# Second cross-attention of a fused transformer block: merges moved into the first two bunches of a slot, and the output bias as three bf16 rows

## The chip, the cores and the metric

The kernel is one program on one core of a Trainium2 chip. Its engines are TensorE (PE; PEld is its weight load), VectorE (DVE), ScalarE (ACT), GpSimd (POOL) and SyncE (SP), each with its own queue of instructions that runs in order and waits on semaphores. The metric is the device time of one execution in microseconds (us), the median of several runs.

## The reference

Input x is 32 sequences of 128 rows by 128 channels, ctx is 32 sequences of 120 rows. Four sublayers follow each other, each added to x:

```python
x = x + L0_xattn(layernorm(x), ctx)      # differential attention, 16 heads
x = x + L0_ffn(layernorm(x))             # causal attention, then 8 experts (top 2), layernorm
x = x + L1_xattn(layernorm(x), ctx)      # the stage that is changed
x = x + L1_ffn(layernorm(x))             # 4 layers of 4 experts (top 2)

def L1_xattn(query, key, value, Wq, bq, Wk, bk, Wv, bv, Wo, bo):
    Q, K, V = query @ Wq + bq, key @ Wk + bk, value @ Wv + bv      # 16 heads of 8
    attn = softmax(Q K^T / sqrt(8))
    return (attn V) @ Wo + bo
```

What ends the second sublayer belongs to the changed stage too: the outputs of the two experts of a row are fetched, weighted, added to H (the input of the experts), normalised and added to x. This is called the merge.

## The kernel before, in words

Five programs run one after the other, each with its own block of five engine queues. Three of them are the function `attention`. The changed one is its third use, with the tag xa1 (in the profile its tiles are called xa_...), from about 879 us to 1180 us of the span. It has N = 16 work items n of nb = 2 sequences each, and is a software pipeline that is written out by hand: every engine loops over slots p from FIRST = -6 to LAST, and in slot p works on items of different ages. No scheduler reorders anything.

In slot p PE does four bunches, numbered rnd = 0 to 3. A bunch holds the scores of item p+1 for its maxima (L945, into the two banks of psA), the scores of item p (L975, into psB) and the subtraction of the maxima (L984). Between the bunches stand the other products: after bunch 0 a transpose of maxima (L1027) and the source of item p+2 (L914), after bunch 1 the projections of item p+2 (L927, L928), after bunch 2 its value rows, after bunch 3 the output projection of item p-1 (L1089 and L1090 in `project_out`). A bunch's two L945 wait until DVE has read the two psA banks of the bunch ahead (semaphore a_free):

```python
after(pe, a_free, 8 * n + 2 * rnd + a - 1)
```

DVE reads them in `head_max` (L684, two reductions for each bunch, one of each bank). Between these four readings DVE does: after the first, `head_split` (L707, which needs ACT's copy hiT of the transposed maxima), `tail_att` and `tail_stats`; after the second, `shifts` (L674), `head_stats` and `tail_att`; after the third, `tail_attT` (L736).

The merges of item p+6 are DVE's in the same slots, p = -6 to 9. `merge_first` (L826) computes zm = ya0 * w0 + H and `merge_second` (L834) zm = ya1 * w1 + zm, two scalar_tensor_tensor instructions of 128x128 each, both inputs in SBUF; the statistics of zm follow in `merge_second` (L655, L659). Before the change `merge_first` stands after the second `tail_att`, ahead of the third reading, and `merge_second` after `tail_attT`, ahead of the fourth.

POOL in slot p: two `queries` (L474, of item p+1; the second waits for the last bunch of slot p-1), `merge_add` (L433, L434, of item p+4, waits for ACT's merge_norm), `rstds` (L443, L445), four indirect DMAs of `gather` (L425, of item p+7), two `keys` (L465, of item p+2, which wait for ACT's copy QK of the projections, L539 and L540). The two `queries` of the next slot follow the `keys` at once where nothing holds them. `merge_first` waits for the gathered rows and for merge_add of item p+4; `gather` waits for an older `merge_second`. Before item 0 reaches PE, the slots -6 to -1 are paced by POOL's gathers.

The bias: `project_out` writes the output bias into psT by a matmul of one row of ones with one row of bo in float32 (L1089), and adds the projection onto it (L1090), for each of the two sequences.

Of the kernel before, what the change touches and what calls it, by code (L numbers as in the profile page):

```python
# [15 lines left out]
BF16 = mybir.dt.bfloat16  # L16
F32R = mybir.dt.float32r
I32 = mybir.dt.int32
ALU = mybir.AluOpType
# [3 lines left out]
P = 128  # L23
# [11 lines left out]
def after(eng, sem, value):  # L35

    if not isinstance(value, int) or value > 0:
        eng.wait_ge(sem, value)


def apart(nc, env):


    nc.vector.memset(env.scratch[:, :], 0.0)
# [36 lines left out]
def attention(nc, env, tag, NB, S, NS, causal, diff, norm, d):  # L81
# [10 lines left out]
    prep, route, merge = d.get("prep"), d.get("route"), d.get("merge")  # L92
    JJ = 8 if diff else 4
    SCALE = 1.0 / float(P // NS) ** 0.5
    X, H, ident = env.X, env.H, env.ident
# [3 lines left out]
    with ExitStack() as ctx:  # L99
        def sb(name, shape, dt=F32):  # L100
            return ctx.enter_context(nc.sbuf_tensor(f"{tag}_{name}", shape, dt))

        def ps(name, shape):
            return ctx.enter_context(nc.psum_tensor(f"{tag}_{name}", shape, F32))
# [3 lines left out]
        def sem(name):  # L108
            sems.append(ctx.enter_context(nc.semaphore(f"{tag}_{name}")))
            return sems[-1]  # L110
# [28 lines left out]
        if causal:  # L139
            srcT = sb("srcT", [P, 2, QW])  # L140
            cm = sb("cm", [P, 2, 4, P], BF16)
            part_of = sb("part_of", [P, 4, P], BF16)
            z = sb("z", [P, 3, nb, P])
            gb = sb("gb", [P, 2, P])
        else:
            srcT = sb("srcT", [P, 2, QW + KW])
            xn = sb("xn", [P, 2, nb, P])
            cx = sb("cx", [P, 3, nb, P])
            qkb = sb("qkb", [P, 2])
            bv = sb("bv", [P, 1])  # L150
            bo = sb("bo", [P, P])
            if not diff:
                one = sb("one", [1, P])
        if prep:
            raw = sb("raw", [P, 2, BANK])
            parts = sb("parts", [P, 2, 2, BANK], F32R)
# [42 lines left out]
        psT = ps("psT", [P, BANK])  # L199

        w_in = sem("w_in")
        c_in = sem("c_in")
# [78 lines left out]
        n_c = 2 + (3 if causal else 0)  # L281
# [5 lines left out]
        def has(n):  # L287
            return 0 <= n < N
# [5 lines left out]
        def group(n, last):  # L294

            for q, slots in enumerate(GROUPS if route else ()):
                if n == slots[-1] or (not last and n in slots):
                    return q
            return None

        def norms(p):
            return any(has(n) for n, _ in normed(p))
# [346 lines left out]
        def _(dve):  # L649
            chain = Chain(dve, dve_chain)  # L650

            def statistics(p, at, parts, last):
                r = (p - FIRST) % 2
                for k in range(nb):
                    mm = nc.vector.bn_stats(stats[:, at + k, :], parts[k])  # L655
                chain.link(mm)
                apart(nc, env)
                for k in range(nb):
                    mm = nc.vector.bn_aggr(mv[:, r, at + k, :], stats[:, at + k, :])  # L659
                if last:  # L660
                    mm.then_inc(stats_ready, 1)
# [78 lines left out]
            def tail_add(n):  # L740
                dve.wait_ge(y_ready, n + 1)
                y = psT[:, 0:QW].rearrange("t (b c) -> t b c", b=nb)
                mine = slice(nb * n, nb * n + nb)
                if causal:
                    dve.wait_ge(xn_ready, n + 1)
                    after(dve, h_done, n - 2)
                    base, to = H[:, mine, :], z[:, n % 3, :, :]
                else:
                    if diff:
                        dve.wait_ge(bo_added, n + 1)  # L750
                    base = to = X[:, mine, :]
                nc.vector.tensor_tensor(to, base, y, ALU.add).then_inc(x_done, 1)

            def tail_stats(n):
                p = n + 2
                dve.wait_ge(x_done, n + 1)
                apart(nc, env)
                statistics(p, TAILN, [z[:, n % 3, k, :] if causal else X[:, nb * n + k, :] for k in range(nb)],
                           not has(p + 4) and not (merge and has(p + 6)))
# [21 lines left out]
            def route_first(q):  # L781
                dve.wait_ge(lg_ready, GROUPS[q][-1] + 1)
                route_choice(q, lg, m1, k1)
# [37 lines left out]
            def merge_first(n):  # L821
                dve.wait_ge(y_in[n % 2], 64 * (n // 2 + 1))
                after(dve, x_merged, n - 1)
                for k in range(nb):
                    b = nb * n + k
                    mm = nc.vector.scalar_tensor_tensor(zm[:, n % 2, k, :], ya[:, n % 2, k, 0, :], env.wab[:, 0, b:b + 1], H[:, b, :],  # L826
                                                        ALU.mult, ALU.add)
                mm.then_inc(y_first, 1)

            def merge_second(n):  # L830
                dve.wait_ge(y_first, n + 1)
                for k in range(nb):
                    b = nb * n + k
                    mm = nc.vector.scalar_tensor_tensor(zm[:, n % 2, k, :], ya[:, n % 2, k, 1, :], env.wab[:, 1, b:b + 1],  # L834
                                                        zm[:, n % 2, k, :], ALU.mult, ALU.add)
                mm.then_inc(y_merged, 1)
                dve.wait_ge(y_merged, n + 1)
                apart(nc, env)
                statistics(n - 6, MERGEN, [zm[:, n % 2, k, :] for k in range(nb)], True)

            if not causal and not diff:
                nc.vector.memset(one[:, :], 1.0)
            nc.vector.memset(nM[:, :, :] if diff else M[:, :, :], 0.0)
            chain.link(nc.vector.memset(mv[:, :, :, :], 1.0))
            dve.wait_ge(w_in, 16 * n_w)
# [16 lines left out]
            for p in range(FIRST, LAST):  # L862
                if diff and has(p - 2):
                    tail_add(p - 2)
                if has(p + 1):
                    head_max(p + 1, 0)
                if has(p) and not diff:
                    head_split(p, 1)
                if has(p - 1):
                    tail_att(p - 1, 0)  # L870
                if norm and has(p - 2):
                    tail_stats(p - 2)
                if group(p - 5, True) is not None:
                    route_second(group(p - 5, True))
                if has(p + 1):
                    head_max(p + 1, 1)
                    if diff:
                        head_split(p + 1, 0)
                if p > FIRST and norms(p - 1):
                    shifts(p - 1)  # L880
                if has(p + 4):
                    head_stats(p + 4)
                if has(p - 1):
                    tail_att(p - 1, 1)
                if merge and has(p + 6):
                    merge_first(p + 6)
                if group(p - 5, True) is not None:
                    route_count(group(p - 5, True))
                if has(p + 1):
                    head_max(p + 1, 2)  # L890
                if has(p - 1):
                    tail_attT(p - 1)
                if route and has(p - 4):
                    route_read(p - 4)
                if merge and has(p + 6):
                    merge_second(p + 6)
                if has(p + 1):
                    head_max(p + 1, 3)
                    head_split(p + 1, 1 if diff else 0)
                if group(p - 5, True) is not None:  # L900
                    route_place(group(p - 5, True))
                if not diff and has(p - 1):
                    tail_add(p - 1)
                if group(p - 4, True) is not None:
                    route_first(group(p - 4, True))

        @block.tensor
        def _(pe):
# [173 lines left out]
            def project_out(n):  # L1082
                pe.wait_ge(attT_ready, n + 1)
                if route:
                    after(pe, lg_ready, n - 2)
                biased = not causal and not diff
                for k in range(nb):
                    if biased:
                        nc.tensor.matmul(psT[:, P * k:P * k + P], one[:, :], bo[0:1, :], start=True, stop=False)  # L1089
                    mm = nc.tensor.matmul(psT[:, P * k:P * k + P], attT[:, P * k:P * k + P], wT[:, 3, :],  # L1090
                                          start=not biased, stop=True)
                mm.then_inc(y_ready, 1)
# [5 lines left out]
            for p in range(-2, LAST):  # L1098
# [31 lines left out]
                if has(p - 1):  # L1130
                    project_out(p - 1)
# [1017 lines left out]
```

## Time and profile before

| | us |
|---|---|
| median of 3 runs (2010.63 to 2013.52) | 2012.13 |
| profiled execution, its own time | 2016.66 |
| its span in the profile | 2014.9 |
| changed stage, first DVE row to last output projection | 879.1 to 1179 |
| PE busy over the span | 1829.9 (91%) |
| DVE, ACT, POOL busy | 1343.9, 1320.6, 917.6 |

A row of the timeline gives start, duration, engine, line, operation, out<-in with shapes, and xN where N neighbouring instructions are merged; the duration is then that from the first start to the last end. A bracket at its end is the idle time of the engine ahead of it and who ended it. A float32 matmul of PE stands as two records (x2). PEclk is the granted clock of TensorE as a share of full speed, so 1.00 is 2.4 GHz and 0.50 is 1.2 GHz; between them is a mean over a stretch with both.

### The profile page before, as it was taken

How to read it: one execution, taken by the hardware profiler on the slowest of the kernel's cores; microseconds unless marked ns; L12 is line 12 of the kernel's file. 1: busy time of each engine (PE TensorE's matmuls, PEld its weight loads, DVE VectorE, ACT ScalarE, POOL GpSimd, SP SyncE). 2: the span in 40 equal slices, each digit the busy share in tenths (PEclk: the TensorE clock that was granted, in tenths of full speed). 3: DMA queues.
4: the chain of work that ended last, by engine and by line, in shares of the span. 5: the costliest groups of instructions: out<-in, count | busy, mean ns of one | idle time of the engine just before them, and what ended most of it. 6: DMA issues, size and time to landing. Idle time of an engine off the chain costs nothing. (4 is left out here: it accounts for less than half of the span.)

```text
span 2014.9 us, 42070 instructions
## 1 busy us (share of the span) xinstructions
PE 1829.9 (91%) x14576; PEld 1324.8 (66%) x14576; DVE 1343.9 (67%) x3749; ACT 1320.6 (66%) x2556; POOL 917.6 (46%) x1146
## 2 busy tenths in 40 slices
PE   6999999699999269935999969999999999999998
PEld 3555555366666158822666647888888888888886
DVE  3787777446776357745877636677777777777775
ACT  2666666335555168822666637888888888888886
POOL 3667444144676700037776414543454345433432
PEclk9999999779999579965889969999999999999999
DMA  4443210000000157721010012211321122111222
GB/s 124 143 137 128 91 71 31 23 1 2 13 19 22 37 197 246 245 70 34 25 29 18 2 37 71 64 43 43 64 64 43 43 64 64 43 43 43 53 53 63
DMA packets 148386, 131.22 MB, mean 65 GB/s; under 512 B 79313, under 2 KB 105297, under 8 KB 145233
## 3 DMA queue, kind: packets, MB, share of 16 engines
q1 hardware_dynamic: 144080, 120.14, 20.3%
q0 software_dynamic: 4096, 8.40, 1.4%
q8 instruction: 119, 1.95, 0.4%
q14 instruction: 91, 0.74, 0.2%
HBM read 88.91 MB, written 39.62 MB: 64 GB/s over the span
## 5 line engine op out<-in xcount | busy, mean ns | idle before, releaser
L1565 DVE TENSOR_TENSOR m_hp<-m_psR,m_hp 128x512 fp32r<-128x512 f32 x512 | 345.4, 686 | 177.2 <-ACT m_psR L1466 175.3
L1465 ACT ACTIVATE m_hp<-m_psR,m_b1f 128x512 fp32r<-128x512 f32 x512 | 355.0, 693 | 139.9 <-PE m_psR L1692 130.3
L1466 ACT ACTIVATE m_psR<-m_psR,m_b1f 128x512 f32<-128x512 f32 x512 | 337.6, 659 | 0.0
L563 ACT ACTIVATE xa_E<-xa_psB 120x512 f32<-120x512 f32 x384 | 208.5, 595 | 160.9 <-PE xa_psB L984 160.9
L684 DVE TENSOR_REDUCE xa_M<-xa_psA 128x4 f32<-128x480 f32 x384 | 234.0, 650 | 96.2 <-PE xa_psA L945 93.0
L1376 POOL TENSOR_TENSOR m_yT<-m_yT,m_yg 128x512 f32<-128x512 f32 x96 | 124.1, 1293 | 318.9 <-DVE m_yg L1578 318.9
L945 PE MATMUL xa_psA<-xa_Kbd,xa_QK 32*128 32x480 f32 x768 | 234.5, 659 | 16.7 <-DVE xa_M L684 8.9
L975 PE MATMUL xa_psB<-xa_Qbd,xa_QK 32*120 32x512 f32 x768 | 230.2, 663 | 0.0
L1690 PE MATMUL m_psR<-m_xe,m_ws 128*128 128x512 f32 x512 | 211.8, 414 | 3.2 <-DVE m_hp L1565 2.9
L1692 PE MATMUL m_psR<-m_xe,m_ws 128*128 128x512 f32 x512 | 203.9, 398 | 0.0
L1691 PE MATMUL m_psR<-m_xe,m_ws 128*128 128x512 f32 x512 | 202.4, 395 | 0.0
L1690 PE MATMUL m_psY<-m_hp,m_ws 128*128 128x512 f32 x512 | 202.0, 395 | 0.0
L1692 PE MATMUL m_psY<-m_hp,m_ws 128*128 128x512 f32 x512 | 201.6, 394 | 0.0
L1691 PE MATMUL m_psY<-m_hp,m_ws 128*128 128x512 f32 x512 | 201.4, 393 | 0.0
L465 POOL TENSOR_TENSOR xa_Kbd<-xa_QK,xa_mask 128x480 f32<-128x480 f32 x96 | 93.0, 990 | 170.8 <-ACT xa_QK L540 170.6
L425 POOL DMA_INDIRECT xa_ya<-rows,pos x64 | 62.3, 974 | 202.4 <-DMA xa_gm<-in_m_g 184.8
L984 PEld LDWEIGHTS xa_psB<-xa_nMT,xa_selm 32*120 32x120 bf16 x1536 | 86.8, 133 | 100.1 <-issue 88.6
L563 ACT ACTIVATE sa_E<-sa_psB 128x512 f32<-128x512 f32 x128 | 69.5, 595 | 87.7 <-PE sa_psB L984 87.7
L1013 PE MATMUL xa_psO<-xa_E,xa_Va 120*32 120x256 f32 (+1 forms) x2048 | 126.5, 343 | 0.0
L684 DVE TENSOR_REDUCE sa_M<-sa_psA 128x4 f32<-128x512 f32 x128 | 82.3, 684 | 62.3 <-PE sa_psA L957 61.3
L1690 PEld LDWEIGHTS m_psR<-m_xe,m_ws 128*128 128x128 f32 x512 | 96.9, 189 | 24.2 <-DVE m_hp L1565 4.6
L1691 PEld LDWEIGHTS m_psY<-m_hp,m_ws 128*128 128x128 f32 x512 | 96.6, 189 | 23.8
(280 smaller groups left out, 4243.1 us busy)
## 6 DMA issues: line engine op xcount, KB each, us to landing
m_gs<-m_gd SPq DMA_DIRECT2D x128, 256.0 KB, 3.7
m_ws<-parts SPq DMA_DIRECT2D x23, 1028.0 KB, 6.1
rows<-xa_blank SPq DMA_DIRECT2D x71, 256.0 KB
parts<-xa_parts SPq DMA_DIRECT2D x16, 512.0 KB, 2.9
m_raw<-in_m_w SPq DMA_DIRECT2D x32, 256.0 KB, 4.2
m_xin<-rows SPq DMA_DIRECT2D x23, 256.0 KB, 2.8
rows<-m_yr SPq DMA_DIRECT2D x23, 256.0 KB, 2.5
xa_raw<-in_m_w SPq DMA_DIRECT2D x16, 256.0 KB, 3.6
```

The costliest lines, as they stand in the source:

```text
L563: nc.scalar.activation(E[0:S, 2 * (rnd % 2) + a, :], psB[0:S, a, :], ACT.Exp).then_inc(e_ready, 1)
L684: nc.vector.tensor_reduce(M[:, rnd // 2, step * r:step * r + 4], psA[:, a, 0:4 * S].rearrange("t (j s) -> t j s", j=4), AX.X, ALU.max, neg ...
L945: mm = nc.tensor.matmul(psA[:, a, 0:4 * S], QK[mine, n % 3, o:o + P], Kbd[mine, n % 2, k, :, :], start=True, stop=not causal)
L975: nc.tensor.matmul(psB[0:S, a, :], QK[mine, n % 3, o:o + S], Qbd[mine, n % 2, k, :, :], start=True, stop=False)
L1013: mm = nc.tensor.matmul(psO[QUAD * j:QUAD * j + QUAD, k, o:o + w], Va[0:S, n % 3, h, :], E[0:S, 2 * (rnd % 2) + a, w * i:w * i + w], start ...
L1376: tt(yT[:, k % 2, :], yT[:, k % 2, :], yg[:, e % 2, :], ALU.add).then_inc(y_summed, 1)
L1465: nc.scalar.activation(hp[:, g % 2, HI, f, :], psR[:, f, :], GELU, bias=bias)
L1466: nc.scalar.activation(psR[:, f, :], psR[:, f, :], GELU, bias=bias).then_inc(h_ready, 1)
L1565: nc.vector.tensor_tensor(hp[:, g % 2, LO, f, :], psR[:, f, :], hp[:, g % 2, HI, f, :], ALU.subtract).then_inc(hlo_ready, 1)
L1690: nc.tensor.matmul(out, stationary(HI), moving(HI), start=start, stop=False)
L1691: nc.tensor.matmul(out, stationary(LO), moving(HI), start=False, stop=False)
L1692: return nc.tensor.matmul(out, stationary(HI), moving(LO), start=False, stop=stop)
```

## The change

It does two things, both in the stage xa1 alone. `merge_first` moves on DVE from after the second `tail_att` to after `tail_stats`, that is from ahead of the third reading of psA to ahead of the second; `merge_second` with the statistics of zm moves from ahead of the fourth reading to ahead of the third. And the output bias is split at the start of the stage into three bf16 rows whose sum is the float32 bias to within bf16's third remainder (rows3, worked out by eleven new small DVE instructions, each waiting for the last); the matmul that puts the bias into psT is then one of 3 rows in bf16 with a [3, 128] tile of ones.

```diff
-                one = sb("one", [1, P])
+                one = sb("one", [3, P], BF16)
+                rows3 = sb("rows3", [3, P], BF16)
+                part = sb("part", [3, P], BF16)
+                left = sb("left", [3, P])
+                which = sb("which", [3, P])
...
                 nc.vector.memset(one[:, :], 1.0)
+                dve.wait_ge(c_in, 16 * n_c)
+                tt = nc.vector.tensor_tensor
+                chain.link(nc.vector.tensor_copy(left[:, :], bo[0:3, :]))
+                for q in range(3):
+                    chain.link(nc.vector.tensor_copy(part[:, :], left[:, :]))
+                    if q:
+                        chain.link(nc.vector.scalar_tensor_tensor(which[:, :], part[:, :], ident[0:3, q:q + 1], which[:, :],
+                                                                  ALU.mult, ALU.add))
+                    else:
+                        chain.link(nc.vector.tensor_scalar(which[:, :], part[:, :], ident[0:3, 0:1], None, ALU.mult))
+                    chain.link(tt(left[:, :], left[:, :], part[:, :], ALU.subtract))
+                chain.link(nc.vector.tensor_copy(rows3[:, :], which[:, :]))
...
                 if norm and has(p - 2):
                     tail_stats(p - 2)
+                if merge and has(p + 6):
+                    merge_first(p + 6)
...
                 if has(p - 1):
                     tail_att(p - 1, 1)
                 if merge and has(p + 6):
-                    merge_first(p + 6)
+                    merge_second(p + 6)
...
                 if route and has(p - 4):
                     route_read(p - 4)
-                if merge and has(p + 6):
-                    merge_second(p + 6)
...
-                        nc.tensor.matmul(psT[:, P * k:P * k + P], one[:, :], bo[0:1, :], start=True, stop=False)
+                        nc.tensor.matmul(psT[:, P * k:P * k + P], one[:, :], rows3[:, :], start=True, stop=False)
```

DVE's queue in a full slot (2 to 9) of the kernel before, from `head_split` to the fourth reading; L684 are the readings of psA, L826 and L834 the two parts of the merge:

```order
L707 SCALAR_TENSOR_TENSOR xa_nMT<-xa_hiT,xa_mask,xa_psT 128x128
...
L684 TENSOR_REDUCE xa_M<-xa_psA 128x4 x2
...
L719 TENSOR_TENSOR xa_att<-xa_psO,xa_rec 128x128
L826 SCALAR_TENSOR_TENSOR xa_zm<-xa_ya,wab,H 128x128 x2
L684 TENSOR_REDUCE xa_M<-xa_psA 128x4 x2
L736 TENSOR_SCALAR xa_attT<-xa_psT,xa_bv 128x256
L834 SCALAR_TENSOR_TENSOR xa_zm<-xa_ya,wab,xa_zm 128x128 x2
L44 MEMSET scratch 128x1
L655 BN_STATS xa_stats<-xa_zm 128x6 x2
L44 MEMSET scratch 128x1
L659 BN_AGGR xa_mv<-xa_stats 128x2 x2
L684 TENSOR_REDUCE xa_M<-xa_psA 128x4 x2
```

The same stretch of the changed kernel, whose lines are five higher up to L856 (the readings are L689, the merges L831 and L839):

```order
L712 SCALAR_TENSOR_TENSOR xa_nMT<-xa_hiT,xa_mask,xa_psT 128x128
...
L831 SCALAR_TENSOR_TENSOR xa_zm<-xa_ya,wab,H 128x128 x2
L689 TENSOR_REDUCE xa_M<-xa_psA 128x4 x2
...
L724 TENSOR_TENSOR xa_att<-xa_psO,xa_rec 128x128
L839 SCALAR_TENSOR_TENSOR xa_zm<-xa_ya,wab,xa_zm 128x128 x2
L44 MEMSET scratch 128x1
L660 BN_STATS xa_stats<-xa_zm 128x6 x2
L44 MEMSET scratch 128x1
L664 BN_AGGR xa_mv<-xa_stats 128x2 x2
L689 TENSOR_REDUCE xa_M<-xa_psA 128x4 x2
L741 TENSOR_SCALAR xa_attT<-xa_psT,xa_bv 128x256
L689 TENSOR_REDUCE xa_M<-xa_psA 128x4 x2
```

Between `head_split` and the third reading there stood L826 alone; now L831 and L839 with its statistics stand there, and nothing but L741 between the third and the fourth.

PE's queue keeps its order; around the output projection it reads now (L1106 is the bias, three rows `rows3` with the ones; before it was L1089 with xa_bo):

```order
L1027 MATMUL xa_psS<-ident,xa_M 128x128
L1013 MATMUL xa_psO<-xa_E,xa_Va 32x128 x8
L1032 MATMUL xa_psO<-ident,xa_OTs 128x128 x4
L1089 MATMUL xa_psT<-xa_bo,xa_one 128x128
L1090 MATMUL xa_psT<-xa_wT,xa_attT 128x128
L1089 MATMUL xa_psT<-xa_bo,xa_one 128x128
L1090 MATMUL xa_psT<-xa_wT,xa_attT 128x128
```

became

```order
L1044 MATMUL xa_psS<-ident,xa_M 128x128
L1030 MATMUL xa_psO<-xa_E,xa_Va 32x128 x8
L1049 MATMUL xa_psO<-ident,xa_OTs 128x128 x4
L1106 MATMUL xa_psT<-xa_rows,xa_one 128x128
L1107 MATMUL xa_psT<-xa_wT,xa_attT 128x128
L1106 MATMUL xa_psT<-xa_rows,xa_one 128x128
L1107 MATMUL xa_psT<-xa_wT,xa_attT 128x128
```

Nothing moved there; the instruction that is replaced is the same one twice a slot.

## Rows read from the trace of the kernel before

**Rows 1.** Timeline of PE: first matmul of slots 1, 10 and 11.
```profile
960.68 0.64 PE L945 MATMUL xa_psA<-xa_Kbd,xa_QK 32*128 32x480 f32 x1 [0.32 <-DVE xa_M L684]
...
1096.89 0.67 PE L945 MATMUL xa_psA<-xa_Kbd,xa_QK 32*128 32x480 f32 x2
...
1109.80 0.67 PE L945 MATMUL xa_psA<-xa_Kbd,xa_QK 32*128 32x480 f32 x2
```

**Rows 2.** Timeline of PE: first matmul of slots 0, 2 and 6.
```profile
946.02 1.64 PE L945 MATMUL xa_psA<-xa_Kbd,xa_QK 32*128 32x480 f32 x2 [4.46 <-DVE xa_M L684]
...
975.77 1.63 PE L945 MATMUL xa_psA<-xa_Kbd,xa_QK 32*128 32x480 f32 x2 [1.53 <-DVE xa_M L684]
...
1036.03 1.64 PE L945 MATMUL xa_psA<-xa_Kbd,xa_QK 32*128 32x480 f32 x2 [0.72 <-DVE xa_M L684]
```

**Rows 3.** Busy time by stretch of 1 us: PE, PEld, DVE, ACT, POOL, PEclk, DMA, GB/s.
```profile
975.00:976.00 1.00, 0.23 (x1) 0.26 (x2) 1.00 (x4) 0.00 (x0) 0.92 (x3) 0.50 0.00 0
985.00:986.00 1.00, 1.00 (x7) 0.86 (x5) 0.60 (x5) 0.00 (x0) 0.00 (x0) 0.90 0.00 0
1009.00:1010.00 1.00, 1.00 (x20) 0.62 (x17) 0.51 (x1) 0.93 (x2) 0.81 (x2) 0.54 0.00 0
1012.00:1013.00 1.00, 1.00 (x16) 0.43 (x8) 0.42 (x5) 0.39 (x1) 0.91 (x1) 0.75 0.59 180
1036.00:1037.00 1.00, 0.97 (x5) 0.79 (x8) 0.96 (x4) 0.00 (x0) 0.92 (x3) 0.70 0.00 0
1043.00:1044.00 1.00, 1.00 (x28) 0.67 (x22) 0.73 (x2) 0.40 (x1) 0.20 (x1) 0.89 0.27 77
```

**Rows 4.** Timeline of DVE in slot 5.
```profile
1024.87 0.35 DVE L707 SCALAR_TENSOR_TENSOR xa_nMT<-xa_hiT,xa_mask,xa_psT 128x128 bf16<-128x128 bf16 x1 [0.28 <-ACT xa_hiT L557]
...
1028.99 0.60 DVE L826 SCALAR_TENSOR_TENSOR xa_zm<-xa_ya,wab,H 128x128 f32<-128x128 f32 x2
1029.51 1.22 DVE L684 TENSOR_REDUCE xa_M<-xa_psA 128x4 f32<-128x480 f32 x2
...
1031.24 3.29 DVE L834 SCALAR_TENSOR_TENSOR xa_zm<-xa_ya,wab,xa_zm 128x128 f32<-128x128 f32 x2
...
1035.26 1.19 DVE L684 TENSOR_REDUCE xa_M<-xa_psA 128x4 f32<-128x480 f32 x2
```

**Rows 5.** Timeline of POOL, end of slot 5 and start of slot 6.
```profile
1030.19 1.94 POOL L465 TENSOR_TENSOR xa_Kbd<-xa_QK,xa_mask 128x480 f32<-128x480 f32 x2
1032.08 2.03 POOL L474 TENSOR_TENSOR xa_Qbd<-xa_QK,xa_mask 128x512 f32<-128x512 f32 x2
```

**Rows 6.** Timeline of PE: fourth bunch of slot 5.
```profile
1030.73 0.71 PE L945 MATMUL xa_psA<-xa_Kbd,xa_QK 32*128 32x480 f32 x2
```

**Rows 7.** Timeline of DVE: the merge of slot -2, POOL in its gathers.
```profile
924.19 0.62 DVE L834 SCALAR_TENSOR_TENSOR xa_zm<-xa_ya,wab,xa_zm 128x128 f32<-128x128 f32 x2
```

**Rows 8.** Timeline of DVE in slot 9: head_split.
```profile
1085.78 0.35 DVE L707 SCALAR_TENSOR_TENSOR xa_nMT<-xa_hiT,xa_mask,xa_psT 128x128 bf16<-128x128 bf16 x1 [0.28 <-ACT xa_hiT L557]
```

**Rows 9.** Timeline of POOL in slot 9: keys.
```profile
1089.95 2.13 POOL L465 TENSOR_TENSOR xa_Kbd<-xa_QK,xa_mask 128x480 f32<-128x480 f32 x2 [3.85 <-ACT xa_QK L540]
```

**Rows 10.** Timeline of DVE in slot -1: merge_second.
```profile
939.06 5.47 DVE L834 SCALAR_TENSOR_TENSOR xa_zm<-xa_ya,wab,xa_zm 128x128 f32<-128x128 f32 x2
```

**Rows 11.** Timeline of POOL in the same slot: queries of item 0.
```profile
941.67 2.03 POOL L474 TENSOR_TENSOR xa_Qbd<-xa_QK,xa_mask 128x512 f32<-128x512 f32 x2
```

**Rows 12.** Timeline of PE: one output projection at full clock.
```profile
1108.14 0.48 PE L1089 MATMUL xa_psT<-xa_bo,xa_one 1*128 1x128 f32 x2
1108.55 0.49 PE L1090 MATMUL xa_psT<-xa_wT,xa_attT 128*128 128x128 f32 x2
```

**Rows 13.** Timeline of PE in the first cross-attention: a bf16 matmul of 128 columns.
```profile
208.53 0.22 PE L1025 MATMUL xa_psS<-identb,xa_nM 128*128 128x128 bf16 x1
208.68 0.67 PE L945 MATMUL xa_psA<-xa_Kbd,xa_QK 32*128 32x480 f32 x2
```

**Rows 14.** Timeline of DVE: its first gathered rows in the stage.
```profile
892.98 0.61 DVE L826 SCALAR_TENSOR_TENSOR xa_zm<-xa_ya,wab,H 128x128 f32<-128x128 f32 x2 [5.23 <-DMA xa_ya<-rows,pos]
```

## Prediction

> **What bounds the kernel now.** I read first where the slots of the changed stage begin on PE, then PE's waits inside it, then the granted clock by the microsecond, and last DVE and POOL side by side in one slot. Slot 10 has no merge and lasts 1109.80 - 1096.89 = 12.91 us [rows 1]; no wait stands ahead of its first matmul or the next slot's, so I take it that this is PE's own work at 2.4 GHz. The nine slots 1 to 9, with merges, last 1096.89 - 960.68 = 136.2 us [rows 1], 20.0 more than nine times 12.91. The reader is to see what these 20 us are. PE waits for DVE's fourth reading at the start of slots, 1.53 us ahead of slot 2 and 0.72 ahead of slot 6, and 4.46 in the filling of the pipeline [rows 2]. After such a wait the clock falls to 1.2 GHz: from the wait to 985.2, that is 9.4 us from PE's return at 975.77; from 1009.1 to 1012.5, 3.4 us; from 1036.4 to 1043.2, 6.8 us [rows 3]. (Where a stretch of 1 us shows 0.90, a fifth of it was at 0.50.) Half of each is lost: 4.7, 1.7 and 3.4 us, 3.3 in the mean. The clock costs more than the waits.
>
> Why DVE is late: in slot 5 `merge_second` takes 3.29 us from 1031.24, where the same pair takes 0.62 when POOL is in its gathers [rows 4, 7]. Beside it POOL does two keys from 1030.19 and two queries until 1034.11 [rows 5]; DVE's pair ends at 1034.53. An instruction of DVE with two inputs in SBUF stands still while POOL's tensor_tensor instructions follow each other without a gap.
>
> By the Trainium skill (SBUF — State Buffer, "The single rule" and its consequences) these two share a port pair, and who issues first holds it "for the whole instruction". By that sentence alone L834 would have waited for one keys instruction, under 1 us; the trace shows it waiting for all that stood behind it too.
>
> **The moved merges.** What decides is DVE's chain from `head_split` to the third reading. `head_split` is set by PE and ACT (it waits 0.28 us for ACT), and from there DVE has no idle row until the third reading in slot 5 [rows 4]: 1024.87 to 1029.51, 4.64 us, in which L826 is 0.52 (1028.99 to 1029.51). PE's fourth bunch comes at 1030.73 [rows 6], 5.86 us after `head_split`, exactly when the third reading ends (4.64 + 1.22 = 5.86). There is no slack. The change keeps L826 in this chain (earlier) and adds `merge_second` with its statistics: the pair 0.62, then 1035.26 - 1034.53 = 0.73 from its end to the next reading [rows 4, 7], together 1.35. Unhindered, the third reading ends 7.21 us after `head_split`, and the fourth bunch's second bank is 1.35 us late, its first some 0.8 (the reading of one bank earlier). That is so in each of the slots 2 to 9; in slot 1, which has no `tail_stats`, I take 0.65. In exchange the fourth reading has only L741 ahead of it, and PE's wait at the start of slots goes. That wait was 0.72 where it occurred; the new one is longer and in every slot.
>
> Does the moved L834 still meet POOL? At full clock keys of slot 5 start at 1030.19, straight after the gathers, and L834 would stand at 1024.87 + 4.64 = 1029.51 to 1030.13, and earlier against POOL by what the bias gives: it passes, closely. But after a stall the clock falls, PE reaches `head_split` later, and POOL's keys are then not held by the gathers but by ACT's QK. In slot 9 that distance is 1089.95 - 1085.78 = 4.17 us from `head_split` [rows 8, 9]. So keys start 4.17 and L834 is due 4.64 after `head_split`: it falls into the first keys instruction. POOL goes on without a gap through both keys (1.93) and the first query (1.04, of 2.03 for two); the second query waits for PE's fourth bunch, which waits for DVE, so there DVE gets in. L834 is released 4.17 + 2.97 = 7.14 after `head_split`, needs about 0.42 (1034.11 to 1034.53), 0.73 of statistics and 1.22 for the reading: 9.5 us [rows 4, 5]. PE is then 9.5 - 5.86 = 3.64 us late, and with such a wait the clock falls again, which makes the next slot the same. I take slot 2 as stalled but not hit, and slots 3 to 9 as hit.
>
> Sum for slots 1 to 9: 0.65 + (1.35 + 3.3) + 7 x (3.64 + 3.3) = 53.9 us lost, where 20.0 were. That is +33.9. The clock's cost is bounded by 1.7 and 4.7 a slot.
>
> In the filling, `merge_second` of slot -1 stood still for 5.47 us and PE waited 4.46 until 946.02 [rows 2, 10]. Moved into the gathers it is free there, and PE then waits for the first query of item 0, at 941.67 + 1.04 = 942.7 [rows 11]: -3.3 us. Slot 0 has few other tasks on DVE; I cost it at nothing.
>
> **The bias in bf16.** PE spends 1108.55 - 1108.14 = 0.41 us on one float32 bias matmul [rows 12], 32 of them, inside PE's own time. A bf16 matmul of 128 columns with another behind it takes 208.68 - 208.53 = 0.15 us [rows 13], but over 128 rows; no row here has 3. Bounds: nothing saved if the weights of the next float32 matmul show instead, 0.41 saved if it hides wholly. I take 0.11 to 0.15, near the row, so 0.3 a matmul, 0.6 a slot: 16 x 0.6 = -9.6 us. It counts in stalled slots too, since PE's part and DVE's part of a slot follow each other there.
>
> **The setup.** Eleven small DVE instructions and a wait for the constants, some 2 us by 0.1 to 0.2 each, stand where DVE idles 5.23 us before the first gathered rows [rows 14]: nothing. Without that cover it would be those 2 us.
>
> **Sum.** 33.9 - 3.3 - 9.6 = +21.0 us. The profiled execution took 2016.7 (4.5 over the median shown), so it would be 2037.7, and the median 2012.1 + 21.0 = 2033.
>
> **The rivals.**
> (a) Stalled, not hit: POOL leaves a gap or the two orders slide apart, so each of slots 2 to 9 loses 1.35 and the clock. 8 x 4.65 + 0.65 = 37.9 against 20.0, less 12.9: +5, 2017 us. Against it: 4.17 and 4.64 are both paced by PE, and in the trace L834 is held wherever it meets a run of POOL's tensor_tensor [rows 4, 10].
> (b) Hit in every other slot, as now: a long low clock that lasts past `head_split` stretches PE's way to the fourth bunch, hides the stall and leaves the next slot at full clock. Four slots at 6.94, four at 1: about 32 + 0.65 against 20, less 12.9: 2012. For it: the kernel before does so; slots 2 and 6 start late and slow, and slot 5 between them is at full clock [rows 2, 4]. Against it: the low clock starts after the fourth bunch now, and `head_split` is over 6 us of full work behind, so even 9.4 us of low clock end before it.
> (c) The other side: the stall is too short to bring the clock down, so L834 always passes in the gathers. The point that decides is whether a wait of 0.8 us on PE lowers the clock. Then 8 x 1.35 + 0.65 = 11.5 lost, against 20.0, less 12.9: -21, 1991 us. For it: PE's wait of 0.32 at 960.68 is followed by a matmul at full pace (0.64, where the one after 1036.03 takes 1.64 for two). Against it: 0.72 lowered it [rows 1 to 3].
> (d) The bias saves nothing, or all: +9.6 or -3.5 on any of these.
>
> **Chances.** Forecast 0.55, (a) 0.12, (b) 0.18, (c) 0.15. The forecast's own range runs from 1.7 us of clock a slot (8 slots, 12.8 less: 2020) to 4.7 (11.2 more: 2044) and with no gain of the bias 2054. 80% range: from inside (c) to the top of that, 2000 to 2052. A measurement of this kernel tells about 0.2%, 4 us. Slower by more: the forecast and most of (a), 0.65. Faster: (c) and part of (b), 0.24. Same: 0.11.
>
> **What would show it.** PE's first matmul of slots 1 and 10 further apart than 136 us, by some 25 (the bias included); PE's wait for DVE's M not at the start of slots but at the fourth bunch, with 3 us each in seven slots; L839 (before L834) about 3.5 us long there, with keys of POOL beside it; low clock in each slot; slot 10 at about 12.3 us; the bias row of PE one record and some 0.1 us long; slot 0 starting 3 us earlier. I am wrong if L839 stays at 0.6 in the full slots, if the clock stays at 1.00 after waits of 0.8, or if the third reading has idle time ahead of it.

## The result and the profile after

| | before, us | changed, us |
|---|---|---|
| median, 4 runs each on one chip | 2011.38 (2010.54 to 2013.52) | 1996.17 (1994.60 to 1997.44) |
| profiled execution, its span | 2014.9 | 1995.1 |
| last output projection of the stage | 1178.45 | 1163.66 |

The ratio is 0.9927, 95% interval 0.9914 to 0.9941: 15.2 us faster, where the forecast was 21 us slower. It is close to rival (c), 1991 us, which had a chance of 0.15.

The timeline of PE shows where slots 1, 10 and 11 start and where PE waits. These rows answer [rows 1, 2]; L962 is the old L945.

```profile
942.65 1.64 PE L962 MATMUL xa_psA<-xa_Kbd,xa_QK 32*128 32x480 f32 x2 [0.20 <-DVE xa_M L689]
...
957.11 0.67 PE L962 MATMUL xa_psA<-xa_Kbd,xa_QK 32*128 32x480 f32 x2
...
979.78 1.14 PE L962 MATMUL xa_psA<-xa_Kbd,xa_QK 32*128 32x480 f32 x3 [0.59 <-DVE xa_M L689]
...
1035.17 1.14 PE L962 MATMUL xa_psA<-xa_Kbd,xa_QK 32*128 32x480 f32 x3 [0.59 <-DVE xa_M L689]
...
1077.76 1.64 PE L962 MATMUL xa_psA<-xa_Kbd,xa_QK 32*128 32x480 f32 x2 [1.64 <-DVE xa_M L689]
...
1085.10 1.17 PE L962 MATMUL xa_psA<-xa_Kbd,xa_QK 32*128 32x480 f32 x2
...
1098.85 0.67 PE L962 MATMUL xa_psA<-xa_Kbd,xa_QK 32*128 32x480 f32 x2
1111.25 0.67 PE L962 MATMUL xa_psA<-xa_Kbd,xa_QK 32*128 32x480 f32 x2
```

The reader is to see three things. The filling is 3.4 us shorter: the first row stood at 946.02 [rows 2]. The wait has gone from the start of slots to the fourth bunch, as forecast, but it is 0.59 us. It is the same in each of the slots 2 to 8, from 979.78 to 1062.87 with 13.85 us between, so (1062.87 - 979.78) / 6. And only in slot 9 is it longer, 1.64. Slots 1 to 9 last 1085.10 - 957.11 = 128.0 us (136.2 before), and a slot without merge 1111.25 - 1098.85 = 12.40 (12.91 before).

Busy time by stretch of 1 us (columns as in [rows 3]; the third number from the end is PEclk):

```profile
979.00:980.00 1.00, 0.41 (x3) 0.25 (x2) 1.00 (x4) 0.87 (x2) 1.00 (x2) 1.00 0.25 66
1035.00:1036.00 1.00, 0.83 (x5) 0.65 (x8) 0.98 (x3) 0.27 (x1) 1.00 (x2) 1.00 0.15 41
...
1077.00:1078.00 1.00, 0.24 (x1) 0.27 (x2) 1.00 (x4) 0.00 (x0) 0.16 (x1) 0.88 0.00 0
1087.00:1088.00 1.00, 1.00 (x24) 0.84 (x22) 0.83 (x2) 0.36 (x1) 0.00 (x0) 0.50 0.00 0
```

Around the waits of 0.59 the clock stays at its upper level, 2.4 GHz. Between slots 1 and 11 it falls to 1.2 GHz once, at the 1.64 of slot 9, from 1077.8 to 1088.0.

DVE in slot 6, which is like every slot from 3 to 8 (answers to [rows 4]), and POOL beside it (answers to [rows 5]):

```profile
1028.42 0.35 DVE L712 SCALAR_TENSOR_TENSOR xa_nMT<-xa_hiT,xa_mask,xa_psT 128x128 bf16<-128x128 bf16 x1 [0.28 <-ACT xa_hiT L562]
...
1033.07 0.61 DVE L839 SCALAR_TENSOR_TENSOR xa_zm<-xa_ya,wab,xa_zm 128x128 f32<-128x128 f32 x2
1034.40 1.19 DVE L689 TENSOR_REDUCE xa_M<-xa_psA 128x4 f32<-128x480 f32 x2
```

```profile
1033.26 0.97 POOL L430 DMA_INDIRECT xa_ya<-rows,pos  x1 [0.30 <-PE xa_psB L1001]
1034.26 1.93 POOL L470 TENSOR_TENSOR xa_Kbd<-xa_QK,xa_mask 128x480 f32<-128x480 f32 x2
```

The chain from `head_split` to the third reading is 1034.40 - 1028.42 = 5.98 us; the forecast said 5.99. `merge_second` is not held: it takes 0.61, and starts 1034.26 - 1033.07 = 1.19 us ahead of keys. In slot 9 no gathers stand ahead of keys. They start as soon as ACT's QK is there, 0.48 us before the pair and not 1.19 after it, so there it meets them and takes 1.65:

```profile
1074.61 1.65 DVE L839 SCALAR_TENSOR_TENSOR xa_zm<-xa_ya,wab,xa_zm 128x128 f32<-128x128 f32 x2
```

```profile
1074.13 1.98 POOL L470 TENSOR_TENSOR xa_Kbd<-xa_QK,xa_mask 128x480 f32<-128x480 f32 x2 [3.37 <-ACT xa_QK L545]
1076.08 1.08 POOL L479 TENSOR_TENSOR xa_Qbd<-xa_QK,xa_mask 128x512 f32<-128x512 f32 x1
```

It ends at 1076.26, soon after the second keys' end at 1076.11. Taken one by one, the pair's first instruction ends at 1075.27, 0.15 us after the first keys instruction (1075.12), and its second 0.15 us after the second. DVE got in once behind each of the two keys, and not only after the query. The bias on PE (answers to [rows 12]):

```profile
1024.60 0.22 PE L1106 MATMUL xa_psT<-xa_rows,xa_one 3*128 3x128 bf16 x1
1024.75 0.49 PE L1107 MATMUL xa_psT<-xa_wT,xa_attT 128*128 128x128 f32 x2
```

1024.75 - 1024.60 = 0.15 us in place of 0.41: 0.26 a matmul, 0.51 a slot.

Where the 15 us come from: the stage ends 14.8 us earlier in these two profiles. Of this 3.6 us had been gained by the start of slot 1 (960.68 to 957.11), 8.2 in slots 1 to 9, 3.8 after slot 11's start (1109.80 to 1098.85 is 10.95; 14.8 less that), and slot 10 gives back 0.8, being 13.75 long with the low clock at its start. The two executions differ by 5 us more behind the stage, where the code is the same. This is why their spans are 19.8 apart and the medians 15.2.

The setup cost nothing, but by little. Its first step and DVE's first gathered rows (answers to [rows 14]):

```profile
885.86 0.21 DVE L850 COPY xa_left<-xa_bo 3x128 f32<-3x128 f32 x1 [5.94 <-DMA xa_selm<-in_c_sel]
...
893.81 0.61 DVE L831 SCALAR_TENSOR_TENSOR xa_zm<-xa_ya,wab,H 128x128 f32<-128x128 f32 x2 [0.26 <-DMA xa_ya<-rows,pos]
```

The small instructions wait for the constants and then take from 885.86 to 889.06, 3.2 us. Of the 5.23 us of idle time ahead of the gathered rows 0.26 are left.

### The profile page after: what moved, and what is told of

Read it like the earlier page. It is cut to its first block and busy times, and to the rows that moved or that the text cites. A ratio compares the mean times of both kernels' runs of the same rounds, so it can differ in the third digit from the quotient of the medians.

```text
span 1995.1 us, 42017 instructions
## 1 busy us (share of the span) xinstructions
PE 1814.7 (91%) x14544; PEld 1316.6 (66%) x14544; DVE 1327.3 (67%) x3760; ACT 1319.8 (66%) x2556; POOL 918.1 (46%) x1146
## 5 line engine op out<-in xcount | busy, mean ns | idle before, releaser
L689 DVE TENSOR_REDUCE xa_M<-xa_psA 128x4 f32<-128x480 f32 x384 | 234.0, 651 | 97.1 <-PE xa_psA L962 93.8
L962 PE MATMUL xa_psA<-xa_Kbd,xa_QK 32*128 32x480 f32 x768 | 232.9, 649 | 14.0 <-POOL xa_Kbd L470 7.5
L992 PE MATMUL xa_psB<-xa_Qbd,xa_QK 32*120 32x512 f32 x768 | 225.8, 651 | 0.0
L689 DVE TENSOR_REDUCE sa_M<-sa_psA 128x4 f32<-128x512 f32 x128 | 82.3, 685 | 62.5 <-PE sa_psA L974 61.5
```

What stands on the lines that cost most here:

```text
L689: nc.vector.tensor_reduce(M[:, rnd // 2, step * r:step * r + 4], psA[:, a, 0:4 * S].rearrange("t (j s) -> t j s", j=4), AX.X, ALU.max, neg ...
L962: mm = nc.tensor.matmul(psA[:, a, 0:4 * S], QK[mine, n % 3, o:o + P], Kbd[mine, n % 2, k, :, :], start=True, stop=not causal)
L992: nc.tensor.matmul(psB[0:S, a, :], QK[mine, n % 3, o:o + S], Qbd[mine, n % 2, k, :, :], start=True, stop=False)
```

## The experiments

Each ran beside the kernel before. Ratios are to that kernel, with their 95% interval.

**1. The merges alone** (the changed kernel with the float32 bias; the setup of the three rows and the bf16 tile of ones, which the lines below do not show, are as in the kernel before too).

```diff
-                        nc.tensor.matmul(psT[:, P * k:P * k + P], one[:, :], rows3[:, :], start=True, stop=False)
+                        nc.tensor.matmul(psT[:, P * k:P * k + P], one[:, :], bo[0:1, :], start=True, stop=False)
```

> The merges moved, the bias left in float32. Theory A (the two parts need each other): PE's float32 bias makes DVE's merge_second come 0.51 us later against POOL's gathers, so it would end about 0.07 us ahead of keys where it ends 0.58 us ahead in the changed kernel; the pair that ended 0.11 us ahead of keys in slot -1 of the kernel before was held 5 us. Then slots 2 to 9 have a held merge_second of some 3.5 us, PE waits about 3 us in each and the clock falls: slower than before by 15 to 35 us. Rival B (the parts only add up): merge_second passes, slots 2 to 8 last 12.91 + 1.45 = 14.36 us each with full clock, about 7 us faster than before, 2004 us.

Measured: 2041.16 us (2038.68 to 2043.75), ratio 1.0149 (1.0132 to 1.0166). 30 us slower than before, 45 slower than with the bf16 bias. DVE, POOL and PE in slot 2:

```profile
977.22 3.92 DVE L834 SCALAR_TENSOR_TENSOR xa_zm<-xa_ya,wab,xa_zm 128x128 f32<-128x128 f32 x2
```

```profile
977.08 0.95 POOL L425 DMA_INDIRECT xa_ya<-rows,pos  x1 [0.30 <-PE xa_psA L945]
978.06 1.93 POOL L465 TENSOR_TENSOR xa_Kbd<-xa_QK,xa_mask 128x480 f32<-128x480 f32 x2
979.95 1.03 POOL L474 TENSOR_TENSOR xa_Qbd<-xa_QK,xa_mask 128x512 f32<-128x512 f32 x1
```

```profile
982.64 1.64 PE L945 MATMUL xa_psA<-xa_Kbd,xa_QK 32*128 32x480 f32 x2 [3.91 <-DVE xa_M L684]
```

The pair starts 978.06 - 977.22 = 0.84 us ahead of keys. Its first instruction passes in 0.34 us; the second, which starts at 977.48, is held until the query has ended. PE waits 3.91, near the forecast's 3.64, and the clock is low from 980.3 to 993.9. Seven of PE's waits in this kernel are 1.00 to 3.95 us, 18.2 together. So the forecast's mechanism exists, with its sizes. It begins otherwise than forecast, at full clock: the pair comes 0.35 us nearer to keys (0.84 against 1.19).

**2. The bias alone** (the merges in their old places, the bias in bf16).

```diff
-                if merge and has(p + 6):
-                    merge_first(p + 6)
...
-                    merge_second(p + 6)
+                    merge_first(p + 6)
...
+                if merge and has(p + 6):
+                    merge_second(p + 6)
```

> The bias in bf16, the merges at their old places. Theory A: PE's part of each slot is 0.51 us shorter, 16 x 0.51 = 8 us, but where a slot starts on DVE's late fourth reading the gain is lost and the wait grows by it, and the falls of the clock stay (low clock after the starts of some of slots 2, 4, 6 and 8): 2 to 6 us faster than before, 2005 to 2009 us. Rival B: all of 8 us shows, 2003 us. Rival C: the shift of 0.51 us changes which slots are hit, and the time goes either way by more than 8 us.

Measured: 2006.49 us (2004.20 to 2007.97), ratio 0.9981 (0.9972 to 0.9991): 4 us, where 16 slots of 0.51 are 8. PE still waits at the start of slots 2, 5, 7 and 9, for 1.71 to 2.04, behind slots 1, 4, 6 and 8 in which `merge_second` takes 3.8 to 4.0 us. It waits once more, 1.08 us, at the fourth bunch of slot 2. PE's two waits of slot 2, and the stretches of 1 us behind them:

```profile
975.79 1.14 PE L962 MATMUL xa_psA<-xa_Kbd,xa_QK 32*128 32x480 f32 x3 [2.04 <-DVE xa_M L689]
...
986.04 1.14 PE L962 MATMUL xa_psA<-xa_Kbd,xa_QK 32*128 32x480 f32 x3 [1.08 <-DVE xa_M L689]
```

```profile
976.00:977.00 1.00, 1.00 (x8) 0.57 (x9) 0.97 (x5) 0.00 (x0) 1.00 (x1) 1.00 0.00 0
989.00:990.00 1.00, 1.00 (x6) 0.67 (x5) 0.71 (x3) 1.00 (x5) 0.15 (x1) 0.50 0.00 0
```

The clock stays up after the wait of 2.04, and falls at 988.45, after the 1.08. One edit alone loses 30 us, the other gains 4, both together gain 15: they are not additive.

**3. The wait a little longer** (DVE writes a tile of its own, here of 128 elements, ahead of the third reading in slots 2 to 9).

```diff
+                    if p >= 2:
+                        nc.vector.memset(pad[:, :], 0.0)
```

> The changed kernel, with one memset of 128 elements on DVE ahead of the third reading in slots 2 to 9: some 0.13 us more, so that PE's wait at the fourth bunch is about 0.72 instead of 0.59 us. Theory A (a wait of 0.7 us on PE lowers the clock, as it did three times in the kernel before, and the next merge_second is then held by POOL): 2015 to 2035 us with low clock in most slots. Rival B (the clock does not fall for a single wait of this size in a slot of 13.9 us; before, it fell for another reason): 8 x 0.13 = 1 us more, 1997 us.

Measured: 1996.79 us (two executions), ratio 0.9932 (0.9912 to 0.9952). PE's waits are 0.7 (six, which the profile now puts down to POOL's keys) and 0.89; the clock stays up until slot 9. No further cost.

**4. The last item's merge in its old place.** This takes away slot 9's wait of 1.64 and its low clock.

```diff
-                if merge and has(p + 6):
+                if merge and has(p + 6) and p + 6 < N - 1:
                     merge_second(p + 6)
...
+                if merge and p + 6 == N - 1:
+                    merge_second(p + 6)
```

> The changed kernel, but merge_second of the last item alone (slot 9, where no gathers follow and keys come earlier) stands at its old place ahead of the fourth reading. Theory A (slot 9's 1.64 us wait of PE and the 10 us of low clock after it come from that one held merge_second): the wait at the fourth bunch of slot 9 goes, the clock stays at 1.00 from the filling to the end of the stage, and 1.5 + 1.1 + 5 = 6 to 8 us are saved, 1989 us. Rival B (the wait only moves to the start of slot 10 and the clock falls there): same time within 2 us.

Measured: 1989.21 us (1987.16 to 1990.38), ratio 0.9891 (0.9875 to 0.9908), 7 us under the changed kernel. PE's waits, from slot 2 on:

```profile
PE xa_psA L964 <- DVE xa_M L689: 4.1, 7, 0.6
```

Seven waits of 0.59, and the clock is at 2.4 GHz from slot 1 to slot 11. One wait of 1.64 us cost about 7 us: the wait, and 10 us at half clock.

**5. A delay of 640 elements at the same place** (0.6 us).

> The changed kernel with one memset of 640 elements on DVE ahead of the third reading in slots 2 to 9, some 0.65 us more: PE's wait at the fourth bunch about 1.2 us and a slot about 14.5 us, merge_second untouched and clear of POOL's keys. Theory A (the clock is what turns a long wait into a held merge_second: it falls at a wait of 1.2 us and the cascade of the forecast starts): above 2020 us, low clock in most slots, merge_second held for over 1 us in some. Rival B (waits of this size do not lower the clock when they stand alone in a slot): 8 x 0.65 = 5 us more, 2002 us, clock at 1.00.

Measured: eight executions from 1996.83 to 2031.35, median 2005.34, ratio 0.9968 (0.9932 to 1.0005). The median lies between the two theories. The profiled one is the slowest, so these rows show what can happen, not the median. PE in slots 2, 3 and 4:

```profile
982.04 1.62 PE L965 MATMUL xa_psA<-xa_Kbd,xa_QK 32*128 32x480 f32 x3 [1.23 <-DVE xa_M L690]
...
1002.07 1.18 PE L965 MATMUL xa_psA<-xa_Kbd,xa_QK 32*128 32x480 f32 x3 [2.42 <-DVE xa_M L690]
...
1022.11 1.13 PE L965 MATMUL xa_psA<-xa_Kbd,xa_QK 32*128 32x480 f32 x3 [2.50 <-DVE xa_M L690]
```

```profile
983.00:984.00 1.00, 1.00 (x7) 0.33 (x4) 0.49 (x1) 0.00 (x0) 0.40 (x1) 0.50 0.00 0
991.00:992.00 1.00, 1.00 (x16) 0.64 (x14) 0.56 (x1) 0.10 (x1) 0.81 (x2) 0.50 0.00 0
```

DVE and POOL ahead of the second wait:

```profile
998.14 1.79 DVE L840 SCALAR_TENSOR_TENSOR xa_zm<-xa_ya,wab,xa_zm 128x128 f32<-128x128 f32 x2
```

```profile
997.81 1.97 POOL L471 TENSOR_TENSOR xa_Kbd<-xa_QK,xa_mask 128x480 f32<-128x480 f32 x2 [1.65 <-ACT xa_QK L546]
```

This is the forecast's chain link by link: a wait of 1.23, the clock falls, keys are then released by QK and not by the gathers, the next merge falls into them, and PE waits 2.42. Two things differ: the release comes after keys (1.79 held, not 3.3), and slot 5, after two hit ones, is clean again. Nor does every such wait lower the clock: in slot 9 of this execution PE waits 1.65 us, until 1113.20, and the clock stays up. The start of the chain is what did not come about at the changed kernel's 0.59.

**6. The merge itself 0.33 us later** (320 elements, directly ahead of `merge_second`).

> The changed kernel with one memset of 320 elements on DVE (some 0.33 us) directly ahead of merge_second in slots 2 to 9, so that merge_second ends about 0.25 us instead of 0.58 us ahead of the start of keys. Theory A (POOL takes what the two engines share some time ahead of the recorded start of keys, more than 0.25 us): merge_second is held about 3.5 us in several slots, above 2020 us. Rival B (it takes it within the last 0.25 us): only the 0.33 us a slot are paid, 1999 us.

Measured: 2003.2 us (1998.31 to 2009.05), ratio 0.9963 (0.9950 to 0.9975). In the profiled execution, 1999.2, slots 2 to 8 have six waits of 0.81 and one of 1.11, without a fall of the clock, and the merge passes. The longest wait and the clock behind it (PEclk 1.00 over 3 us), then POOL and DVE in slot 6:

```profile
1008.39 1.14 PE L965 MATMUL xa_psA<-xa_Kbd,xa_QK 32*128 32x480 f32 x3 [1.11 <-DVE xa_M L690]
```

```profile
1010.00:1013.00 3.00, 3.00 (x41) 2.08 (x41) 1.29 (x5) 2.69 (x8) 1.14 (x2) 1.00 0.02 5
```

```profile
1034.42 1.17 POOL L431 DMA_INDIRECT xa_ya<-rows,pos  x1 [0.30 <-PE xa_psB L1004]
1035.61 1.93 POOL L471 TENSOR_TENSOR xa_Kbd<-xa_QK,xa_mask 128x480 f32<-128x480 f32 x2
```

```profile
1034.30 0.33 DVE L907 MEMSET xa_pad<- 128x320 f32 x1
1034.54 0.49 DVE L840 SCALAR_TENSOR_TENSOR xa_zm<-xa_ya,wab,xa_zm 128x128 f32<-128x128 f32 x2
```

The gather is 0.2 longer than its 0.95, and keys move away with it: the pair starts 1.07 ahead of them and ends 1035.61 - 1035.03 = 0.58 ahead, as in the changed kernel (1034.26 - 1033.68). So this execution did not try the shorter distance that it was made for. The spread of 11 us suggests that other executions did not all get by so well; no trace of them shows it.

**7. Both statistics steps behind `tail_attT`** (`tail_stats` and `head_stats` leave the chain that the third reading waits for).

```diff
-                if norm and has(p - 2):
+                if norm and has(p - 2) and not merge:
                     tail_stats(p - 2)
...
-                if has(p + 4):
+                if has(p + 4) and not merge:
...
+                if merge and has(p - 2):
+                    tail_stats(p - 2)
+                if merge and has(p + 4):
+                    head_stats(p + 4)
```

The lines that follow from the move are not shown: which of the statistics steps raises the signal for POOL, and a tile of its own for the small memset in `tail_stats`.

> The changed kernel with tail_stats and head_stats (0.69 and 0.68 us on DVE) moved from ahead of the second and third reading to after tail_attT, ahead of the fourth reading. Theory (DVE's chain from head_split to the third reading is what makes each merge slot 1.45 us longer than slot 10): the chain falls from 5.98 to 4.6 us, below the 5.86 us at which PE comes, PE waits nowhere in slots 1 to 8, and with slot 9's merge_second earlier than keys by 0.3 us its held merge goes as well: 8 x 1.45 + 6 = 17 us less, 1979 us. Rival (the fourth reading, now behind 1.4 us more of work, becomes late for the next slot, or POOL's rstds wait for the later statistics): the wait moves to the start of the next slot, 1990 to 2000 us.

Measured: 1981.15 us (1978.83 to 1981.59), ratio 0.9847 (0.9831 to 0.9864): the fastest version, 30 us under the kernel before. The view of PE's waits lists none from 944 to 1120, and the merge's row repeats after 12.57 us (12.40 without a merge). The whole stretch, first of this kernel, then of the changed one:

```profile
944.00:1120.00 176.00, 176.00 (x2187) 111.84 (x2183) 136.34 (x492) 132.13 (x296) 131.03 (x147) 0.98 0.09 23
```

```profile
944.00:1120.00 176.00, 170.22 (x1986) 108.40 (x1983) 127.49 (x462) 120.48 (x270) 122.37 (x138) 0.95 0.09 23
```

**8. Only `tail_stats` behind `tail_attT`** (the first half of 7).

> As the run with both statistics late, but only tail_stats (0.69 us) is moved: half the dose. Theory: each of slots 2 to 9 is 0.69 us shorter than in the changed kernel, 13.2 us, 5 us in all, and whether slot 9's merge_second is held decides about 6 us more: 1985 to 1991 us. Rival (the wait is not DVE's chain): no change, 1996 us.

Measured: 1985.79 us (1983.85 to 1988.14), ratio 0.9877 (0.9860 to 0.9893). DVE, the merge of two slots in a row:

```profile
1027.19 0.60 DVE L840 SCALAR_TENSOR_TENSOR xa_zm<-xa_ya,wab,xa_zm 128x128 f32<-128x128 f32 x2
...
1040.37 0.60 DVE L840 SCALAR_TENSOR_TENSOR xa_zm<-xa_ya,wab,xa_zm 128x128 f32<-128x128 f32 x2
```

13.18 us a slot, 0.67 under the changed kernel's 13.85; the second step took a further 0.61.

**9. The merges alone, with a gap on POOL between the last gather and keys.**

```diff
+                if merge and p >= 2 and has(p + 7):
+                    nc.gpsimd.memset(gap_pad[:, :], 0.0)
```

> The run e1_merges_alone with one addition: in slots 2 to 8 POOL sets a 128x256 tile of its own to zero between the last gather and the first of the keys' additions, so that the keys no longer follow the gather at once. The bias stays float32. Theory A: in e1 the merge in slot 2 was held (3.92 us) because it began 0.07 to 0.40 us behind the start of the gather and POOL's run of additions, which keeps VectorE out, in effect begins about 0.6 us ahead of its recorded start when it follows a gather directly. With the gap the merge gets past (about 0.6 us), PE's waits stay near 1 us and the clock stays up: 2000 to 2010 us. Rival B: the memset keeps VectorE out as the additions do, or the hold stays for another reason: the merge in slot 2 again takes 3.5 us or more and the time is 2030 us or more.

Measured: 2032.37 us (2028.62 to 2040.47), ratio 1.0102 (1.0085 to 1.0119). Neither theory has it whole: the hold is gone from slot 2 and stands in slot 3. POOL and DVE in the two:

```profile
980.08 0.33 POOL L521 MEMSET xa_gap_pad<- 128x256 f32 x1
980.36 1.93 POOL L466 TENSOR_TENSOR xa_Kbd<-xa_QK,xa_mask 128x480 f32<-128x480 f32 x2
...
994.28 0.33 POOL L521 MEMSET xa_gap_pad<- 128x256 f32 x1
994.56 1.93 POOL L466 TENSOR_TENSOR xa_Kbd<-xa_QK,xa_mask 128x480 f32<-128x480 f32 x2
```

```profile
979.26 0.61 DVE L837 SCALAR_TENSOR_TENSOR xa_zm<-xa_ya,wab,xa_zm 128x128 f32<-128x128 f32 x2
...
993.64 3.99 DVE L837 SCALAR_TENSOR_TENSOR xa_zm<-xa_ya,wab,xa_zm 128x128 f32<-128x128 f32 x2
```

The pair passes 1.10 ahead of keys and is held 0.92 ahead of them. From slot 2 to slot 3 DVE goes 14.38 us on and POOL 14.20, so the pair drifts into keys. The gap moves keys by 0.28 us, which is not enough. In slot 4 the pair is nearer still, 1016.93 - 1016.40 = 0.53, and passes; there POOL has been idle ahead of keys:

```profile
1016.40 0.60 DVE L837 SCALAR_TENSOR_TENSOR xa_zm<-xa_ya,wab,xa_zm 128x128 f32<-128x128 f32 x2
```

```profile
1016.93 1.93 POOL L466 TENSOR_TENSOR xa_Kbd<-xa_QK,xa_mask 128x480 f32<-128x480 f32 x2 [3.45 <-ACT xa_QK L543]
```

**10. Experiment 7 with the float32 bias.**

```diff
-                        nc.tensor.matmul(psT[:, P * k:P * k + P], one[:, :], rows3[:, :], start=True, stop=False)
+                        nc.tensor.matmul(psT[:, P * k:P * k + P], one[:, :], bo[0:1, :], start=True, stop=False)
```

> The run e7_stats_late (both statistics steps moved behind the step that the reading waits for) with the output bias in float32 again. Theory A: without the statistics the merge comes about 1.4 us earlier than in e1, well inside the gathers, so it is not held although the bias costs 0.5 us more a slot; PE does not wait, the clock stays up, and the time is e7's 1981 plus 16 slots of 0.51 us, about 1989 us. That would say that the bias mattered to this change only by its place in time. Rival B: the float32 bias by itself brings the hold or lowers the clock: over 2010 us, with merges of 3 us or more.

Measured: 1988.21 us (1987.73 to 1989.81), ratio 0.9890 (0.9873 to 0.9906), 7.1 over experiment 7. With room in the chain the bias is worth its own 0.51 us a slot (8 forecast) and no more; without it (experiment 1) it is worth 45.

## Why the prediction was wrong

- **Right: the place and the size of the new wait's cause.** The chain is 5.98 us (5.99 forecast), the wait stands at the fourth bunch in slots 2 to 9, the filling gives 3.4 (3.3), and slot 1 loses 0.63 (0.65). A slot with merge costs 13.85 - 12.40 = 1.45 over one without (1.35). The fourth bunch starts 0.88 us late (0.8 forecast): it stands 3.59 us behind the third, where in slot 11 it is 2.71. PE sees 0.59 of it as idle time, since the third bunch also ends 0.2 us later.
- **Wrong, the step that decided: "with such a wait the clock falls again".** I took 3.3 us of clock a slot and had 0.72 in [rows 2, 3] as its proof. Seven waits of 0.59 did not lower the clock, nor did 0.7 to 0.89 in experiment 3 and 0.81 to 1.11 in experiment 6. Waits of 1.23 (experiment 5) and 1.64 did. The four waits at slot starts in the kernel before (1.53, 0.73, 0.72 and 0.73, at slots 2, 4, 6 and 8) each had a fall within 2 us of them, so the rows that I went by were right; that the same size at the fourth bunch does the same was an assumption. Size and place together do not settle it either: the 2.04 at a slot's start in experiment 2 was followed by no fall until after the 1.08 in the same slot.
- **Wrong, and hung on it: "slots 3 to 9 as hit".** At full clock the pair passes, as I had written ("it passes, closely"). Only slot 9 was hit, and not by a low clock: it has no gathers, so keys come at once with QK. That was the larger term, 7 x 3.64 = 25.5 us of waits, and 23.1 of clock with it. Slots 1 to 9 lost 128.0 - 9 x 12.40 = 16.4 us where I had 53.9. Of this 0.63 is slot 1, 10.35 slots 2 to 8 (the first is 0.2 longer than the others' 1.45), and 5.4 slot 9. Where DVE is let in was wrong as well: in experiment 5 and slot 9 it got in after the second keys, not after the query, and was held 1.65 to 1.8 us, not 3.3. In the forecast's own terms the measured sum is 16.4 - 20.0 = -3.6 us in slots 1 to 9, -3.4 in the filling and -8.2 by the bias, together -15.2. The forecast had +33.9, -3.3 and -9.6; rival (c) had -8.5, -3.3 and -9.6, and lacked mainly what slot 9 costs.
- **Right in mechanism, wrong in where it begins.** Experiments 1 and 5 show the cascade at 2041 and up to 2031 us. In experiment 1 it starts from the pair's distance to keys, 0.84 us, and not from a low clock. I had not asked how near is too near. With a gather straight ahead of keys (or a gather and experiment 9's memset) the pair passed when it started 1.05 us or more ahead of them, and was held at 0.92, 0.84 and 0.72 ([rows 10], keys at 939.78). The changed kernel, at 1.19, is 0.1 to 0.3 us on the good side.
- **The bias: mis-sized slightly, and costed apart from the rest.** 0.51 a slot against 0.6, so 8.2 in place of 9.6. But its weight lay in that 0.35 us of distance. I had named this ("plus what the bias gives") and then made two separate sums.
- **Setup**: nothing, as forecast, but with 0.26 us to spare. I had put it at some 2 us; it took 3.2, and began only when the constants had landed at 885.86.

How the two edits' times fit: a 0.5 us shorter slot puts the merge 0.35 us further ahead of keys. By which path PE's 0.5 us becomes 0.35 between DVE and POOL I read from rows only, and did not test.

Not settled: what decides whether the clock falls. At the fourth bunch 0.59 to 1.11 us left it up and 1.23 and 1.64 lowered it, but 1.08 in experiment 2 was followed by a fall and 1.65 in slot 9 of experiment 5 was not. So it isn't one fixed size of wait. Experiment 5 spreads by 35 us from one execution to the next with the same code.

## What to carry to other kernels

When a step is moved into a chain without slack, ask two questions of the trace: how long is the resulting wait, against waits at that same place that lowered the clock and that did not, and how far is the moved instruction from the neighbour that can hold it; a forecast whose two halves each rest on a margin of 0.3 us should be split evenly between them. Do not sum edits apart where one of them shifts the other in time: here the same bias edit was worth 4, 7 or 45 us. And look for what else stands in that chain and isn't urgent; moving the statistics out gave as much again as the change itself.

## What the runs showed of the hardware

- A pair of VectorE instructions with both inputs in SBUF (0.6 us) took 3.9 us because of a run of GpSimd tensor_tensor instructions that by the records began only 0.84 us after the pair had. The first of the pair passed; the second, 0.58 us ahead of the run, was held (experiment 1). With an indirect DMA issue (or that and a memset) directly ahead of the run, 1.05 us of lead sufficed and 0.92 did not. So VectorE is kept out some time before the first tensor_tensor's recorded start, or that record is late. Where GpSimd had idled ahead of the run, 0.53 us of lead sufficed (experiment 9, slot 4).
- Where GpSimd had idled for its input ahead of the run and the pair started inside it, VectorE got in once after each of the run's first two instructions (the pair took 1.65 and 1.79 us), not at the end of the run.
- TensorE's clock stayed at 2.4 GHz with 0.59 us of idle time in each 13.85 us. After one wait of 1.64 us it stood at 1.2 GHz for 10 us, with TensorE busy. A wait of 2.04 us (experiment 2) and one of 1.65 (experiment 5) left it up, so the size of a single wait does not decide.
- A bias matmul of 3 bf16 rows and 128 columns costs 0.15 us ahead of a float32 one, as one of 128 rows did [rows 13]; the float32 one with a single row costs 0.41.
